# A four-layer attention kernel on one core: the turned mask of the first layer written by VectorE instead of ScalarE, with new step orders

## The diff under test

VectorE writes the turned mask (`set_mask_k`), and ScalarE keeps only the mask for the maxima. The single semaphore for the masks becomes two, `mask_set` and `mask_t`; PE and the loads of the masks wait on the one that belongs to their mask. VectorE writes masks 0 and 1 after it has split the maxima, and masks 2 to 7 each after the exp two steps earlier. The order strings of all four engines are new, with other places for nearly every letter.

```diff
-    m_split=4, nm=2, m_t=2, m_sb=4, opened=1, mask_set=16, mx_step=3,
+    m_split=4, nm=2, m_t=2, m_sb=4, opened=1, mask_set=8, mask_t=8, mx_step=3,
...
 ORDER = {
-    "pe": "AAGAGMMMAGMGMGAAGMGMGAGAMGMAGGMAGGGAAGGGGGGGGGGGAGGGGGAGMGAALAALAAALLAALLAAAAAAAAAAALALAALALAAAAAAALALAALAAAAAAAAAAALALLAALALALALAAALAAAAAAALALAL",
-    "act": "GLMAGMGAMAGGGMMMMAGAAGGAMAMMGGAAAGGGGGGGGGGGAGGAAAAAALAAAAALAAAAAAAAALAMAALLAAAAAAAAAALLLLLLLAAAAAAAALAALAAALLLAAAAAL",
-    "pool": "AAAAAAAAAAAAAAGMMMMMMLLLLLMLMLAAAAMALLAMMLLALLLLLLLLL",
-    "dve": "AMMMMAGMMGMAMMAGAMMGMMAGGAGGAMMAGGGGGAAAGGAGAGAAAALAALLLLAALAAAALLAAAAAAAAAAAAAAAAAAAAAAAAAAAAAAAAAAAAALLLLLLLLLLAAAAALLLLAL",
+    "pe": "AGMMGAMGMMGGAAGGMGMAAGAMAGMGGAMGGGAGGAGAGAGAGGGGGGMGGGGGGGAAAAAAAAAAAAAALAAAAALAALAALAAAAALALAALLAALAALAAALAALALAAALALALALLAAAALAAAALAALALAAAALAL",
+    "act": "GLMGMGAMMMAGGGAGMAGAGAMAMMGGAAAGGMAAGGGGMGGGGGGGAAAAAAAALAAALAAALAAAAALAAAAALLLLLLLLLAAAAAAALALAAAAAALALAAAL",
+    "pool": "AAAAAAAAAAAAAAMMMMMMGLLLLMMAAMLAALLLAMAMLLLALLLLLLLLL",
+    "dve": "AMMMMGMMAGMMAMGAGAMMMGAGGGMAAMGGGGGAAMAAAAAAAGGGGLAAAAAAAAAAAAAAAAALLAALAAAAAAAAAAALAALALAAAAAAALAAAAAAALAAAAAAAALLLLLLLLAAAAALLLALL",
 }
...
 # PE, before it adds scores into two banks
-                    pe.wait_ge(sem["mask_set"], at(j, "mask_set", (8 if keys_out else 0) + 4 * c + m + 1))
+                    if keys_out:
+                        pe.wait_ge(sem["mask_t"], at(j, "mask_t", 4 * c + m + 1))
+                    else:
+                        pe.wait_ge(sem["mask_set"], at(j, "mask_set", 4 * c + m + 1))
...
 # ScalarE
-                act.wait_ge(sem["m0t_in"], at(j, "m0t_in"))
-                for m in range(2):
-                    act.wait_ge(sem["max_read"], at(j, "max_read", AT0 + 7 + m))
-                    set_mask(m, M0T)
-                    if m == 0:
-                        yield
-                yield
                 maxima_turned(1)
                 yield
                 for m in range(8):
-                    if m != 5:
-                        exp_pair(AT0 + m)
-                        if m < 6:
-                            yield
-                            act.wait_ge(sem["exp_done"], at(j, "exp_done", AT0 + m + 1))
-                            set_mask(m + 2, M0T)
-                    if m == 4:
-                        yield
-                        exp_pair(AT0 + 5)
-                        yield
-                        act.wait_ge(sem["exp_done"], at(j, "exp_done", AT0 + 6))
-                        set_mask(7, M0T)
+                    exp_pair(AT0 + m)
                     yield
...
 # VectorE
+                def set_mask_k(m):
+
+                    if m < 2:
+                        dve.wait_ge(sem["max_read"], at(j, "max_read", AT0 + 7 + m))
+                    else:
+                        dve.wait_ge(sem["exp_done"], at(j, "exp_done", AT0 + m - 1))
+                    bank = 2 * (m % 2)
+                    dve.tensor_copy(PB[:, bank:bank + 2, :].rearrange("p b (h s) -> p (b h) s", s=P),
+                                    M0T[:, m // 4, None, :].broadcast_to([P, 8, P])).then_inc(sem["mask_t"], 1)
...
                 split_in_three(NM[:, :, :], NR[:, :, :], lambda k: QN0[:, :, :, 24 + k])
+                yield
+                dve.wait_ge(sem["m0t_in"], at(j, "m0t_in"))
+                for m in range(2):
+                    set_mask_k(m)
+                    yield
...
                 for m in range(8):
+                    if m < 5:
+                        set_mask_k(m + 2)
+                        yield
                     if m == 4:
                         products_out(0, AT0 + 4)
+                        yield
+                        set_mask_k(7)
                         yield
                         normalise(0, slice(4, 6), H0, HD0, 1)
```

More of the change, by code:

```diff
@@ L92 @@
 ORDER = {
-    "pe": "AAGAGMMMAGMGMGAAGMGMGAGAMGMAGGMAGGGAAGGGGGGGGGGGAGGGGGAGMGAALAALAAALLAALLAAAAAAAAAAALALAALALAAAAAAALALAALAAAAAAAAAAALALLAALALALALAAALAAAAAAALALAL",
-    "act": "GLMAGMGAMAGGGMMMMAGAAGGAMAMMGGAAAGGGGGGGGGGGAGGAAAAAALAAAAALAAAAAAAAALAMAALLAAAAAAAAAALLLLLLLAAAAAAAALAALAAALLLAAAAAL",
-    "pool": "AAAAAAAAAAAAAAGMMMMMMLLLLLMLMLAAAAMALLAMMLLALLLLLLLLL",
-    "dve": "AMMMMAGMMGMAMMAGAMMGMMAGGAGGAMMAGGGGGAAAGGAGAGAAAALAALLLLAALAAAALLAAAAAAAAAAAAAAAAAAAAAAAAAAAAAAAAAAAAALLLLLLLLLLAAAAALLLLAL",
+    "pe": "AGMMGAMGMMGGAAGGMGMAAGAMAGMGGAMGGGAGGAGAGAGAGGGGGGMGGGGGGGAAAAAAAAAAAAAALAAAAALAALAALAAAAALALAALLAALAALAAALAALALAAALALALALLAAAALAAAALAALALAAAALAL",
+    "act": "GLMGMGAMMMAGGGAGMAGAGAMAMMGGAAAGGMAAGGGGMGGGGGGGAAAAAAAAALAAALAALAAAAALAAAAALLLLLLLLLAAAAAAALALAAAAAALALAAAL",
+    "pool": "AAAAAAAAAAAAAAMMMMMMGLLLLMMAAMLAALLLAMAMLLLALLLLLLLLL",
+    "dve": "AMMMMGMMAGMMAMGAGAMMMGAGGGMAAMGGGGGAAMAAAAAAAGGGGLAAAAAAAAAAAAAAAAALLAALAAAAAAAAAALAALALALAAAAAAALAAAAAAALAAAAAAAALLLLLLLLAAAAALLLALL",
 }
@@ L291, in load @@
                 if j_free is not None:
-                    sp.wait_ge(sem["mask_set"], at(j_free, "mask_set", 8))
+                    sp.wait_ge(sem["mask_set"], at(j_free, "mask_set"))
                 sp.dma_start(M0[:, :, :], mv[j]).then_inc(sem["m0_in"], 16)
@@ L298, in load @@
                 if j_free is not None:
-                    sp.wait_ge(sem["mask_set"], at(j_free, "mask_set"))
+                    sp.wait_ge(sem["mask_t"], at(j_free, "mask_t"))
                 sp.dma_start(M0T[:, :, :], mtv[j]).then_inc(sem["m0t_in"], 16)
@@ L872, in exp_pair @@
                     act.activation(PROB[:, slot:slot + 2, :], PB[:, bank:bank + 2, :], ACT.Exp).then_inc(sem["exp_done"], 1)
[L874 to L878, removed]
                 def set_mask_q(m):
@@ L883, in set_mask_q @@
                         act.wait_ge(sem["max_read"], at(j, "max_read", AT0 + m - 1))
-                    set_mask(m, M0)
+                    bank = 2 * (m % 2)
+                    copy(PB[:, bank:bank + 2, :].rearrange("p b (h s) -> p (b h) s", s=P),
+                         M0[:, m // 4, None, :].broadcast_to([P, 8, P])).then_inc(sem["mask_set"], 1)
                 def keys_turned():
```

## The program it belongs to

```python
scores = jnp.einsum('bkgld,bksd->bkgls', q, k) * scale
scores = scores + encoder_attention_mask[:, :, None, :, :]      # 32 heads, 8 key heads, 128 x 128
attn = jax.nn.softmax(scores, axis=-1)
out = jnp.einsum('bkgls,bksd->bkgld', attn, v)
...
x = out @ Wo + bo + hidden_state                                # then a layer norm
```

## The kernel as it stood

| | |
|---|---|
| time, median of 3 runs | 1386.97 us (1385.77 to 1389.65) |
| the profiled execution, its own time | 1386.31 us |
| its span in the profile | 1384.5 us, mean granted clock 0.826 |
| PE busy | 1050.3 us (76%) |
| VectorE (DVE) busy | 854.8 us (62%) |
| ScalarE (ACT) busy | 687.8 us (50%) |
| GpSimd (POOL) busy | 222.2 us (16%) |

### One profiled run, no edit

The page is one execution under the profiler, slowest core; times in us unless marked ns, Lnnn a source line. Parts: engine busy times, 40 slices in busy tenths (PEclk is TensorE's granted clock), DMA queues, the critical chain, the costliest instruction groups (busy, mean ns, idle before and its releaser), DMA issues. The chain is left out here.

```text
span 1384.5 us, 20363 instructions
## 1 busy us (share of the span) xinstructions
PE 1050.3 (76%) x8339; PEld 617.2 (45%) x8339; DVE 854.8 (62%) x1552; ACT 687.8 (50%) x996; POOL 222.2 (16%) x316
## 2 busy tenths in 40 slices
PE   3576778788778779787778878787888878777774
PEld 2232445355443545354444545345453545335433
DVE  5453636875487745975487745876478654874253
ACT  1725674456625665346625655356635555344112
POOL 0030004210132003210132002210032001320120
PEclk9976969896879859897889959797698978887676
DMA  6000000000000000000000000000000000000000
GB/s 205 24 10 9 1 20 14 9 1 28 5 17 2 9 20 14 9 1 9 24 11 9 1 28 14 9 0 9 24 10 9 1 9 1 1 1 8 1 0 8
DMA packets 25588, 20.27 MB, mean 15 GB/s; under 512 B 10676, under 2 KB 22420, under 8 KB 25239
## 3 DMA queue, kind: packets, MB, share of 16 engines
q1 hardware_dynamic: 25494, 18.97, 4.6%
HBM read 16.86 MB, written 2.10 MB: 14 GB/s over the span
## 5 line engine op out<-in xcount | busy, mean ns | idle before, releaser
L1298 DVE TENSOR_REDUCE NM<-PB 128x4 f32<-128x1024 f32 (+1 forms) x192 | 224.5, 1217 | 103.5 <-PE PB L501 96.0
L872 ACT ACTIVATE PROB<-PB 128x1024 f32<-128x1024 f32 x192 | 186.5, 1023 | 46.8 <-PE PB L576 42.1
L1222 POOL TENSOR_TENSOR A<-A,RR 128x512 f32<-128x512 f32 x64 | 81.5, 1274 | 256.8 <-DVE A L1634 256.8
L391 PE MATMUL PB<-IDH,QN 128*128 128x128 f16 x768 | 69.5, 253 | 51.4 <-DVE QN L1535 19.0
L567 PE MATMUL PB<-KT,QT 25*128 25x256 f16 x512 | 60.3, 333 | 57.9 <-DVE NM L1298 48.3
L1200 POOL TENSOR_TENSOR RSTD<-VE,NHALF 128x2 f32<-128x2 f32 x16 | 11.2, 698 | 579.4 <-DVE VE L1568 579.4
L1634 DVE TENSOR_TENSOR_SCAN A<-WS,A 128x512 f32<-128x512 f32 x64 | 99.2, 1550 | 2.2
L851 ACT ACTIVATE PB<-M 128x1024 f32<-128x1024 f32 x64 | 64.3, 1021 | 46.4 <-DVE NM L1298 39.5
L391 PEld LDWEIGHTS PB<-IDH,QN 128*128 128x128 f16 x768 | 57.2, 115 | 67.0 <-DVE KN L1370 21.6
L584 PE MATMUL PB<-PROB,V 128*32 128x256 f32 x1024 | 70.8, 395 | 10.3 <-DVE EX L1468 9.9
L797 PE MATMUL PB<-VT,SREP 128*128 128x512 f32 x128 | 73.4, 665 | 4.4 <-DVE A L1631 3.8
(11 more groups left out here) (228 smaller groups left out, 2211.9 us busy)
## 6 DMA issues: line engine op xcount, KB each, us to landing
CXT<-in_turned SPq DMA_DIRECT2D x8, 512.0 KB, 3.6
W<-in_wall SPq DMA_DIRECT2D x1, 2272.0 KB, 9.2
X<-in_x SPq DMA_DIRECT2D x8, 256.0 KB, 2.7
C<-in_ctx_in SPq DMA_DIRECT2D x8, 256.0 KB, 2.7
out_x<-OUT SPq DMA_DIRECT2D x8, 256.0 KB, 2.3
M<-in_mask SPq DMA_DIRECT2D x8, 128.0 KB, 2.1
M0T<-in_mask_t SPq DMA_DIRECT2D x8, 128.0 KB, 2.1
W<-in_wall SPq DMA_DIRECT2D x1, 1024.0 KB, 8.2
```

The source lines that it names most:

```text
L391: last = pe.transpose(h16(bank)[:, P * k:P * k + P], src[:, P * k:P * k + P], IDH[:, :])
L872: act.activation(PROB[:, slot:slot + 2, :], PB[:, bank:bank + 2, :], ACT.Exp).then_inc(sem["exp_done"], 1)
L1222: tt(A3[:, d], A3[:, d], RR[:, :, :, :], ALU.mult).then_inc(sem["pr3"], 1)
L1298: dve.tensor_reduce(dst, PB[:, bank:bank + 2, :].rearrange("p b (h s) -> p b h s", s=width), X_AXIS, ALU.max, negate=True).then_inc(sem["m ...
```

## Timing with the edit

The kernel now needs 5.0% more time.

The changed kernel takes 1459.12 us (median of 4, 1454.58 to 1460.01), beside 1388.12 us of the kernel before in the same runs: a ratio of 1.0503, with a 95% interval of 1.0482 to 1.0524. It is 71 us slower.

A forecast was written before the change was run, and what follows sets the result against it. ScalarE was taken to set the pace in the first attention layer's exps; moving masks off it saves 2.3 us a pair, 18 us over eight pairs, so 1387 - 18 = 1369 us, between 1353 and 1385.

The forecast's parts named there:

- The step that failed: Stages beside the first layer's exps: new step orders shift as much again as the 18 us either way, counted as nothing.
- The pace of the exps: First attention layer's exps: exp, mask and scores go round in about 3.2 us for two exps, against 4 us before.
- the gain of 2.3 us a pair: First layer's exps: of 6.2 us of masks leaving ScalarE, at most 3 us return over eight exps; 2.3 counted.
- The lower clock: PE: denser work at a lower granted clock would take back only part of the gain; no size given.
- Still has room: VectorE in the first layer's exps: with the masks it rises from 7.50 to some 15 of 20 us busy.
- The rival: VectorE's fixed order: a misplaced mask holds up the exps, 1.5 us lost per pair, 1399 us; chance of slower 0.10.

## Review

### Why the prediction was wrong

The forecast was 1369 us (1353 to 1385) and faster; the kernel takes 1459 us. The main cause is in the order strings, not in the mask: with the masks left on ScalarE and only the new orders taken over, the kernel took 1454.6 us, 67 us more than the 1387.6 of before. The largest part of it is one move: with the head of layer 3 (normalisation, token shift, first projection and five mixes of the pair before) put back among the first attention layer's exps in that kernel, it took 1404.7 us, 50 us less.

The pairs are compared below by stretches. The first exps run from ScalarE's copy of the turned queries to its copy of the finished products; behind them come the projections and norm, the second layer's maxima, the second layer's exps, and the rest. The numbers are medians of pairs 2 to 7 unless a pair is named.

- **The step that failed:** that the new orders shift as much again either way in the stages beside the exps, and so count for nothing. The new strings move the head of layer 3 out of the first exps, where VectorE and TensorE had room (7.5 and 14.2 us busy of 20, with ScalarE at 17.1), into stretches that had little. Projections and norm grew from 17.5 to 22.7 us a pair, the second maxima from 25.1 to 30.8, the second exps from 24.4 to 27.5, and the rest fell from 69.2 to 66.6: some 11.5 us lost net, not 2.3 either way. The diff showed the move: after the third layer's last steps the old string of TensorE goes `AALAALAAALLAALL`, the new one has fourteen `A` before its first `L`. The windows of the projections and the second maxima in the third pair, of before and then of after, show how full they were (start and end, length, then the busy us of TensorE, its weight loads, VectorE, ScalarE and GpSimd, the granted clock, DMA; the second maxima of this pair are 2.3 us above the median of before):

```profile
370.70:388.20 17.50, 16.86 (x94) 11.38 (x94) 9.62 (x29) 6.23 (x16) 4.08 (x12) 1.00 0.06 17
388.20:415.60 27.40, 20.06 (x125) 11.79 (x126) 23.31 (x34) 6.29 (x11) 8.62 (x16) 0.69 0.04 12
```

```profile
382.00:405.10 23.10, 18.54 (x94) 12.63 (x93) 11.37 (x31) 6.61 (x17) 2.37 (x3) 0.80 0.06 15
405.10:436.00 30.90, 26.77 (x155) 16.14 (x153) 25.80 (x39) 6.91 (x12) 13.24 (x26) 0.81 0.00 1
```

- **The pace of the exps was right, the gain from it was not.** The forecast was a round of 3.2 us for two exps; the trace of after has one exp every 1.55 us, against 2.0 before, and VectorE's mask takes 1.24 us, hardly more than the 1.22 taken from its copy out of the banks. But the gain of 2.3 us a pair was counted as if all eight exps kept that pace. The first pair runs with nothing interleaved, so the orders don't touch this stretch there: 21.09 us in all three kernels with the masks on ScalarE, 20.04 or 20.05 in all four with full masks on VectorE. That is 1.0 us. In the kernel before the last two exps already follow each other without a mask between them; after the change the last mask queues behind the copy of the products on VectorE, and the last two exps begin 2.55 us apart (371.85 and 374.40 us in the third pair).
- **The first exps gained only 0.5 us, as what the exps won was lost behind them.** They end 14.6 us after the turned queries instead of 19.6: 3.8 us of it is the head that no longer stands among them, 1.2 the masks. ScalarE was therefore not alone in setting the pace before. From the last exp to the copy of the products it is then 6.6 us instead of 2.1. In the third pair the eight matmuls that turn the first half's products take 1.97 us there instead of 1.09, and the 32 products of the second half 3.88 instead of 1.93, 2.8 us together; four matmuls of the head add 1.1.
- **The lower clock** was named in the forecast, but for denser work on TensorE and as a small loss. It came with work that was less dense: in the first exps of the third pair TensorE was busy 15.4 of 21.3 us at a granted clock of 0.76 before, and 14.6 of 21.2 at 0.54 after. Over the kernel it is busy 54 us longer with the same matmuls. Behind the last exp the slow matmuls are on the path: 2.3 to 2.8 us a pair there, 16 to 20 us over seven pairs, an estimate from the lengths of the turns and products in pairs 2 to 7. The second exps show it too: in the changed kernel with the head moved back they take 25.9 us in the third pair, at 1.00, and 27.5 in the fourth, at 0.94, with the same 218 matmuls. Three matmuls more per pair at the head of the first exps raised the clock there, but not behind the last exp, and the kernel took 1465.2 us; so it stays open how much of the 71 us a higher clock would give back. What lowers it is open too: the 32 products are as slow with the old orders once the masks are on VectorE (3.64 us).
- **"Still has room" was read from busy time.** VectorE is idle 12.5 of 20 us among the first exps, but with the old orders kept and only the masks moved, at the one set of places that was tried, the kernel took 1438.2 us, and that stretch 27.2 instead of 21.7 us: 2.9 us in the exps, 2.7 behind them, where the 32 products take 3.64 us instead of 1.93. Masks must be written between an exp and the next scores, the head's steps wait for TensorE and ScalarE, and one fixed queue serves both. The head among the exps costs 3.8 us a pair with the masks on ScalarE and 7.8 with them on VectorE; with six masks of each pair cut to a quarter it still costs 7.4, and the kernel took 1412.2 us. So waiting in the queue is the larger part of that mismatch, not the mask's length. The changed kernel moves the head aside, pays the 67 us instead, and has nearly the same time with the mask on either engine (1459.1 and 1454.6 us). With the head put back beside the masks on VectorE it is 1445.2 us: both places are bad once the masks are there.
- **The rival named a mechanism that the changed kernel does not have.** A mask that stands wrongly in VectorE's fixed order was to hold up the exps, at 1.5 us a pair and 1399 us. That happens with the old orders, at 2.9 us a pair. In the changed kernel the exps end 5.0 us sooner, and it is slower for what was moved behind them. That it is slower, as the rival had it, does not bear the rival out.

Some 16 us of the new orders' cost are left with masks and head both back (1404.7 against 1388.6 us). The second layer's exps are 3.1 us a pair longer there. About half of that goes with TensorE's clock: in the second pair of that kernel they take 25.9 us at a granted clock of 1.00, in the later ones 27.5 at 0.94, with the same 218 matmuls. Which of the moved steps does the rest was not tried.

### What to carry to other kernels

When a change reorders whole queues, write out which foreign steps stand in the stretch that it speeds up, before and after, and price where they land; a stretch bound by one engine is worth as much for what it hides as for its own length. Idle time of an engine with a fixed order is room only for steps whose waits fit: before moving a step of a tight round to it, check what it would queue behind. Time the two halves of such a change apart, the move and the orders, since here either alone cost about as much as both (50 us for the masks on VectorE with the old orders, 67 for the new orders alone, 71 for both). And follow a faster stretch to its end: here the exps ended 5.0 us sooner, and 4.5 us were lost between them and the copy of the products. A run that raises the clock speaks only for the place where it is raised.

### What the runs showed of the hardware

VectorE's fp32 copy from SBUF into the banks takes 1226 ns for 1024 elements a partition and 421 ns for 256, means of one run, the one with short masks. That is 805 ns for 768 elements, 1.05 ns for each, and some 150 ns fixed.

```profile
L1290 DVE COPY PB<-M0T 128x256 f32<-128x256 f32 x48 | 20.2, 421 | 50.0 <-ACT PROB L875 50.0
L1290 DVE COPY PB<-M0T 128x1024 f32<-128x1024 f32 x16 | 18.9, 1226 | 0.0
```

The Trainium skill, "VectorE: DVE Perf Modes", section "Why PSUM operands drop a tier", says that an fp32 operand in PSUM holds VectorE to its plain rate. By that rule, with the 0.96 GHz of its section "Specifications", an element takes 1.04 ns as an estimate; the 1.05 ns of this trace agree.

The granted clock of a stretch did not by itself give the length of its matmuls. In the first pair of the kernel before, the window from 55 to 65 us has a granted clock of 1.00, and eight products took the same 1.08 us there as in after's exps at 0.54:

```profile
55.00:65.00 10.00, 7.09 (x72) 2.56 (x72) 1.22 (x1) 9.84 (x11) 0.00 (x0) 1.00 0.01 2
```

```profile
58.44 1.08 PE L507 MATMUL PB<-PROB,V 128*32 128x256 f32 x8
```
